# Issuing two small indirect gathers before the last four scatters instead of after them

### What does this kernel compute?

```python
h = maximum(layernorm(x), 0)                       # 100000 nodes x 128, float32
W = relu(edge_attr @ w1 + b1) @ w2 + b2            # 25000 edges, 50 features each
messages = W * h[dst]
agg = segment_sum(messages, src, num_segments=100000)
out = x + (h + agg) @ lin_w + lin_b
```

### Which lines change?

The two gathers of the list, with the waits ahead of them, move into a function that is called when the loop over the groups comes to its last one. They stand ahead of its four scatters instead of behind them. The waits for all scatters and the scatter of the sums stay where they are.

```diff
+            def fetch_list():
+
+                pool.wait_ge(lidx_ready, 1)
+                nc.gpsimd.indirect_dma_start(
+                    lsrc_i[:, :], None, src_rows,
+                    bass.IndirectOffsetOnAxis(ap=lidx[:, :], axis=0)).then_inc(lsrc_gathered, 16)
+                for s in range(RING):
+                    pool.wait_ge(y_stored[s], 16 * ((NG - s + RING - 1) // RING))
+                nc.gpsimd.indirect_dma_start(
+                    ry[:, :], None, y_dram,
+                    bass.IndirectOffsetOnAxis(ap=lidx[:, :], axis=0)).then_inc(ry_gathered, 16)
+
             for g in range(NG):
+                if g == NG - 1:
+                    fetch_list()
                 for k in range(QUAD):
                     scatter(g, k)
-
-
-            pool.wait_ge(lidx_ready, 1)
-            nc.gpsimd.indirect_dma_start(
-                lsrc_i[:, :], None, src_rows,
-                bass.IndirectOffsetOnAxis(ap=lidx[:, :], axis=0)).then_inc(lsrc_gathered, 16)
-            for s in range(RING):
-                pool.wait_ge(y_stored[s], 16 * ((NG - s + RING - 1) // RING))
-            nc.gpsimd.indirect_dma_start(
-                ry[:, :], None, y_dram,
-                bass.IndirectOffsetOnAxis(ap=lidx[:, :], axis=0)).then_inc(ry_gathered, 16)
             for k in range(QUAD):
                 pool.wait_ge(scattered[k], 16 * NG)
```

### Where does the old version spend its time?

The page is one execution under the profiler, slowest core; times in us unless marked ns, Lnnn a source line. Parts: engine busy times, 40 slices in busy tenths (PEclk is TensorE's granted clock), DMA queues, the critical chain, the costliest instruction groups (busy, mean ns, idle before and its releaser), DMA issues.

```text
span 763.3 us, 14504 instructions
## 1 busy us (share of the span) xinstructions
PE 571.1 (75%) x3649; PEld 423.2 (55%) x3649; DVE 571.8 (75%) x2566; ACT 481.1 (63%) x1154; POOL 612.8 (80%) x651
## 2 busy tenths in 40 slices
PE   2999999999999999999999999999999200000000
PEld 2878787878878878878655566556556200000000
DVE  7999999999999999999799999999999200000001
ACT  4788988988889889888677777777777000000000
POOL 4788888888888888888388888888888888888883
PEclk9999999999999999999999999999999655555555
DMA  8689889889898898895566666667666433443341
GB/s 311 233 322 327 315 327 329 322 317 330 325 329 316 325 333 320 319 326 218 190 104 113 114 124 117 112 123 120 111 114 114 63 34 35 36 36 34 34 36 17
DMA packets 79307, 147.41 MB, mean 193 GB/s; under 512 B 9623, under 2 KB 60492, under 8 KB 66990
## 3 DMA queue, kind: packets, MB, share of 16 engines
q1 hardware_dynamic: 44574, 121.26, 45.1%
q0 software_dynamic: 34704, 25.85, 24.3%
HBM read 69.67 MB, written 77.40 MB: 193 GB/s over the span
## 4 chain that ended last, share of the span: by engine, by line
PE 51%; DVE 18%; POOL 16%; issue 10%; DMA 2%; DVEq 1%; ACT 1%; SPq 0%; POOLq 0%
PE ps L446 24%; POOL out_dram L390 16%; PE ps L438 15%; DVE eqs L877 8%; PE ps L448 8%; DVE stat L860 3%; PE ps L514 1%; DVE xs L903 1%; PE ps L498 1%; DMA out_dram<-xdst,sidx 1%; DVE stat L785 1%; PE ps L455 1%; DVEq L860 1%; DVE chain L736 1%; DMA xs<-x_dram 0%
## 5 line engine op out<-in xcount | busy, mean ns | idle before, releaser
L390 POOL DMA_INDIRECT out_dram<-xdst,sidx x196 | 305.8, 1560 | 71.0 <-issue 54.2
L593 ACT ACTIVATE hn<-xs,chain 128x128 f32<-128x128 f32 x539 | 232.0, 487 | 1.2 <-DVE chain L772 1.2
L355 POOL DMA_INDIRECT xdst<-x_dram,dst_i x196 | 191.3, 976 | 32.4 <-issue 32.4
L446 PE MATMUL ps<-lw_sb,hT 128*128 128x128 f32 x1568 | 211.9, 278 | 0.0
L446 PEld LDWEIGHTS ps<-lw_sb,hT 128*128 128x128 f32 x1568 | 191.2, 192 | 3.5 <-issue 1.0
L785 DVE BATCH_NORM_STATS2 stat<-xs 128x6 f32<-128x128 f32 x784 | 177.8, 274 | 1.6 <-DMA xs<-x_dram 1.6
L780 DVE TENSOR_TENSOR xs<-ps,xs 128x512 f32<-128x512 f32 x196 | 134.8, 688 | 16.4 <-PE ps L448 6.3
L438 PE MATMUL ps<-ident,hn 128*128 128x128 f32 x784 | 130.0, 289 | 13.7 <-POOL hn L349 12.7
L349 POOL TENSOR_SCALAR hn<-xs,chain 128x128 f32<-128x128 f32 x245 | 110.2, 455 | 33.4 <-DVE chain L772 27.7
L877 DVE SCALAR_TENSOR_TENSOR eqs<-ps,srcg,before 128x384 bf16<-128x384 f32 x196 | 116.7, 607 | 0.0
L438 PEld LDWEIGHTS ps<-ident,hn 128*128 128x128 f32 x784 | 83.2, 142 | 58.7 <-issue 45.3
(11 more groups left out here) (103 smaller groups left out, 523.1 us busy)
## 6 DMA issues: line engine op xcount, KB each, us to landing
xs<-x_dram SPq DMA_DIRECT2D x48, 1024.0 KB, 7.0
out_dram<-xs SPq DMA_DIRECT2D x48, 1024.0 KB, 4.9
y_dram<-xdst SPq DMA_DIRECT2D x49, 256.0 KB, 2.7
xs<-attr_t_dram SPq DMA_DIRECT2D x49, 100.0 KB
xdst<-x_dram,dst_i POOLq DMA_INDIRECT x196, 4.5
out_dram<-xdst,sidx POOLq DMA_INDIRECT x196
xs<-x_dram SPq DMA_DIRECT2D x2, 512.0 KB, 4.1
out_dram<-xs SPq DMA_DIRECT2D x4, 256.0 KB, 3.3
```

What stands on the lines that cost most here:

```text
L355: nc.gpsimd.indirect_dma_start(xdst[:, t, :], None, x, bass.IndirectOffsetOnAxis(ap=dst_i[:, t:t + 1], axis=0)).then_inc(gathered_early if ...
L390: nc.gpsimd.indirect_dma_start(out, bass.IndirectOffsetOnAxis(ap=sidx[:, t:t + 1], axis=0), xdst[:, t, :], None, compute_op=ALU.add).then_ ...
L446: nc.tensor.matmul(ps[:, QUADS + q, k * P:(k + 1) * P], hT[:, q, k * P:(k + 1) * P], lw_sb[:, :], start=(k == 0), stop=False, skip_group_c ...
L593: last = nc.scalar.activation(hn[:, q, k, :], xs[:, s, t, :], ACT.Identity, bias=chain[:, s, 7, t:t + 1], scale=chain[:, s, 6, t:t + 1])
```

### How fast was the old version?

| What | us |
|---|---|
| Time before, median of 3 runs | 765.78 (765.68 to 765.87) |
| The profiled execution's own time | 765.01 |
| Its span in the profile | 763.3 |
| GpSimd (POOL): 196 scatters, busy | 305.8, 1.560 each |
| GpSimd (POOL): 196 gathers of phase one, busy | 191.3, 0.976 each |
| GpSimd's list gathers in the tail, `lsrc_i` and `ry`, busy | 1.01 and 0.97 |
| GpSimd's last scatter, `rsum`, busy | 1.64 |

### Faster or slower?

The kernel needs nearly the same time, 0.34% less.

In seven runs each, the changed kernel took 762.79 us (762.16 to 763.58) and the kernel before 765.68 us (764.63 to 765.87). The ratio is 0.9966 (95% interval 0.9954 to 0.9978), which on 765.7 us is 2.6 us faster (1.7 to 3.5). The profiled execution took 762.79 us, with a span of 761.1 us.

The account below looks back on a forecast made before the run. GpSimd's issue of scatters, one every 1.86 us, was taken to bound the late kernel. The sums' scatter would start at 748.05 + 3.35 + 0.8 = 752.2 instead of 753.83, gaining about 1.6 us: 764.1 us, range 763.7 to 764.6.

Parts of the forecast that it names:

- the path from the first gather to the sums: At the kernel's end, from first list gather to finished sums: 5.75 us, shorter than the four scatters beside it, so hidden.
- only GpSimd at work from about 590 us on: Late stretch of the kernel: GpSimd alone works, issuing a scatter every 1.86 us, with nothing else in its way.
- the whole round trip: Behind the last ordinary scatter: the removed exposure of 8.37 us up to the sums' scatter, replaced by 2.59 + 4.15.
- the gathers' issue ahead of the last scatter: Two list gathers moved ahead of the last four scatters: 2.59 us of GpSimd time, delaying the last scatter's start.
- 3.35 us for its landing: Behind the last ordinary scatter: its own landing stays exposed, estimated at 3.3 to 3.4 us after its start.
- 0.8 us to the sums' scatter: From the last scatter's landing to the sums' scatter: 0.77 us plus a little for the register step, 0.8 to 0.85.
- the last scatter's start: Last ordinary scatter: its start moves from 745.46 to 748.05 us, pushed by the gathers' 2.59 us.
- The case that the prediction named for a slower kernel: Last scatter lands about 6 us after its start, giving 766.8 us; slower by over 0.2% had chance 0.02.

### Why was the prediction right in its direction and wrong in its size?

**The outcome and its main cause.** The changed kernel takes 762.79 us against 765.68, a ratio of 0.9966, or 2.6 us less (1.7 to 3.5). The main cause is that the gathers' round trip no longer stands exposed behind the last ordinary scatter, so that only that scatter's own landing does: this gave 1.35 us of the 2.2 us by which the two profiled spans differ. Before, the sums' scatter (the last one of all, which adds the list's sums to the output) could start only 8.37 us after that scatter's start, since the gather of the source numbers, its landing and 3.0 us of VectorE and TensorE work stood in between. This is the chain of the kernel before there:

```profile
747.32 2.63 DMA lsrc_i<-src_rows_dram,lidx
...
751.82 0.81 PE ps L563 x2
...
752.72 0.30 DVE rsum L1066
753.02 0.02 issue
```

Now 2.69 us more stand ahead of the last ordinary scatter, and 4.33 us remain behind it: 8.37 - 2.69 - 4.33 = 1.35. The rest, 1.04 us less 0.18 us of a later first scatter, is a quicker pace in the 191 scatter intervals ahead of the edit, whose cause is not found. Below, the tail is the time from the start of the 192nd scatter, the last one ahead of the moved gathers, to that of the sums' scatter, and the pace is that of the 191 intervals up to the 192nd.

**Right: what is hidden.** The prediction said that the path from the first gather to the sums is shorter than the four scatters beside it and so drops out. The first gather started 0.30 us after the scatter ahead of it had ended, so it waited for nothing, and the sums were ready at 744.69 us, with the last scatter starting at 747.29. With twelve scatters behind the gathers instead of four, the stretch from the last scatter to the sums' scatter was 4.22 us, against 4.33 and 4.21 in two profiles of the changed kernel: there was nothing more to hide. One reading was off, without consequence: the prediction had only GpSimd at work from about 590 us on, but VectorE worked until 600.9 us (750.04 - 149.10).

**Right: both gathers are needed, and what counts is what the sums hang on.** The prediction took the whole round trip out of its sum, not a number of instructions. With the gather of the source numbers alone ahead, the tail gained 0.30 us; with that of the y rows alone ahead it lost 1.26 us. With both ahead and both issued a second time at the old place, with nothing reading what they fetched, it still gained 1.23 us. So issuing gathers there costs little as long as nothing hangs on them; what counted was that the sums did.

**Nearly right: what becomes exposed.** The forecast had 2.59 us for the gathers' issue ahead of the last scatter, 3.35 us for its landing and 0.8 us to the sums' scatter, in all a gain of 1.6 us. Measured were 2.69 us (the scatters behind the gathers took 1.62, 1.58 and 1.57 us instead of 1.56), 3.32 us and 1.01 us. That is 0.3 us of gain too much. The last term was mis-sized: the 0.77 us that it started from stood behind a single wait, the one for the sums. Here the chain has the last scatter's wait, two register steps and the wait for the sums ahead of the issue, which took 0.29 us before its last 0.72.

**Wrong: that all ahead of the edit stays as it was.** The prediction carried the last scatter's start over from the old trace, 745.46 + 2.59 = 748.05 us, and took the change of the tail for the change of the time. The scatter started at 747.29 us, 0.76 us sooner. With the measured tail alone, the time would have been 765.68 - 1.35 = 764.3 us, inside the stated range of 763.7 to 764.6; it is the pace that put it below. In the five other profiles of kernels in which a list gather stands ahead of ordinary scatters, the scatters up to there were 0.9 to 1.1 us quicker as well; in the four further profiles of kernels with none ahead, they were within 0.1 us of the old 356.15 us. With the gathers both behind and only swapped, with a single wait moved, or with a gather of `x` added among the scatters, nothing of it appeared. Timed runs agree in most cases: tail plus pace lies within the 95% interval of nine of ten comparisons, the tail alone in six. So the missing 1 us, which 0.18 us of a later first scatter lessens, follows the order of the transfers, though it shows in the scatters that come before the edited lines; it isn't noise, nor is it part of the mechanism that was forecast. The case that the prediction named for a slower kernel, a last scatter that lands 6 us after its start because it follows two gathers on the queue, did not come true: it landed after 3.32 us.

**Where the landing time goes.** Busy time of the DMA engines around the last scatter in the changed kernel (after the stretch and its length: busy time and count of PE, PEld, DVE, ACT, POOL, then the clock, the DMA engines' busy share and GB/s):

```profile
748.90:749.10 0.20, 0.00 (x0) 0.00 (x0) 0.00 (x0) 0.00 (x0) 0.00 (x0) 0.50 0.00 0
749.10:749.30 0.20, 0.00 (x0) 0.00 (x0) 0.00 (x0) 0.00 (x0) 0.00 (x0) 0.50 0.00 0
749.30:749.50 0.20, 0.00 (x0) 0.00 (x0) 0.00 (x0) 0.00 (x0) 0.00 (x0) 0.50 0.60 26
749.50:749.70 0.20, 0.00 (x0) 0.00 (x0) 0.00 (x0) 0.00 (x0) 0.00 (x0) 0.50 1.05 72
749.70:749.90 0.20, 0.00 (x0) 0.00 (x0) 0.00 (x0) 0.00 (x0) 0.00 (x0) 0.50 1.03 115
749.90:750.10 0.20, 0.00 (x0) 0.00 (x0) 0.00 (x0) 0.00 (x0) 0.00 (x0) 0.50 0.85 98
750.10:750.30 0.20, 0.00 (x0) 0.00 (x0) 0.00 (x0) 0.00 (x0) 0.00 (x0) 0.50 0.17 18
750.30:750.50 0.20, 0.00 (x0) 0.00 (x0) 0.00 (x0) 0.00 (x0) 0.00 (x0) 0.50 0.00 0
```

The scatter starts at 747.29, GpSimd is done with it at 748.85, the DMA engines move its rows from about 749.3 to 750.3, and the landing is seen at 750.61. Of 3.32 us, 1.56 is issue, about 0.5 passes before the first row moves, up to 1.0 is movement, and 0.3 to 0.5 comes after the last row.

The Trainium skill, "DMA: Bandwidth & Descriptors", section "Anatomy of one DMA — SWDGE (gpsimd) path", puts a fixed 2.0 us on a transfer issued from GpSimd, most of it the write receipt behind the last byte. The trace agrees with a cost of that order: from the end of issue to the landing, the movement included, it has 1.76 us for this scatter of 64 KB, and 1.62 us (2.63 - 1.01) for the gather of 128 source numbers in the kernel before. It does not agree with where the time is spent: at most 0.5 us lies behind the last row, and the measurement decides.

**Still open.** What sets the pace is not found. The runs speak against the program's length and line numbers (three blank lines left the pace slow, and it was slow and quick in programs of the same instructions), the place of a wait, two gathers more behind the last scatter, their order there, and just any gather among the scatters. That the moved gather must be one of the list's fits all profiles but was not shown alone, since only a gather of `x` was tried in its stead. With the y rows ahead alone, the profile has the quick pace while the timed runs came out 0.8 us above tail plus pace; that profile is of the quickest of eleven executions, so whether the others had the quick pace stays open. Each pace is read from a single profile, the changed kernel's from two.

### What carries over to other kernels?

When a tail consists of "issue, wait for landing, compute, issue", ask which requests are ready early, and issue them ahead of the last steady work of the same queue; put ahead everything that the result hangs on, since one of two requests left behind gave back 1.05 of 1.35 us here, and the wrong one alone made the tail longer. Price the new tail by the landing of the last steady transfer plus the time from its wait to the next issue (3.32 + 1.01 us here), and expect nothing from moving the requests further ahead once they are hidden. A long train of equal instructions multiplies small shifts: 5.5 ns in each of 191 intervals was 1.0 us, beside 1.35 us in the tail, so measure the train's pace in both traces before the whole gain is put down to the edit.

### What did the runs show of the hardware that was not expected?

- GpSimd's time to issue one and the same indirect scatter differed with the order of indirect transfers elsewhere in the program: median 1561 ns in the profiles of all five kernels with no list gather ahead of ordinary scatters, 1553 or 1554 ns in all six profiles with one. It isn't a quicker engine all round: the gathers of the first phase took 975 to 977 ns on average in the first kind, and in the second 979 to 982 in five profiles and 975 in the one with the gathers issued once more behind.
- It also changes within one execution: with both gathers ahead of the last twelve scatters, a scatter took 1.55 us ahead of them, then 1.62, 1.58, 1.57, and 1.56 us to the end (median 1553 ns ahead, 1559 ns in the last eight). Behind a single list gather the last ones were back at 1554 ns.
- A scatter that follows two gathers took 0.06 us more than the later ones behind it (1.62 against 1.56), one that follows a single gather 0.02 to 0.03 (1.58 against 1.55 or 1.56).
- In the changed kernel 1.01 us pass from the landing of the last ordinary scatter, for which GpSimd had waited, to the start of the sums' scatter, and 0.72 us of it come after the last wait. In the kernel before, 0.77 us came after the wait for the sums. Between transfers that wait for nothing it is 0.30 us.
